# Heads in pairs on two halves of the array, stack transfers from GpSimd, and an earlier first chunk

## The edit

Paired heads, another order of halves, other issuers.

Every head takes 64 rows of a stack, and two heads share one place, the even one in rows 0 to 63 and the odd one in 64 to 127. The halves go in the order even head first half, odd head first half, even head second half, odd head second half; the raw groups of a step are issued between its two score matmuls. Stored rows have 272 numbers in place of 267. The bias load of a half follows the store of the next half's first chunk (before: of its second chunk). The stacks of the attention are issued by GpSimd between its own steps, and four half buffers take the place of two whole ones. Additions, output projection and moments of the last halves come at other steps. In the first block the first chunk is loaded and summed first, and its lags follow the first convolution. The diff, cut to its core:

```diff
+STACK = 64
 
...
+STEP = 4
 QUERIES, KEYS = 0, 1
...
+        self.STORED = 272
...
-    place = head % stack.shape[1]
+    pair, side = divmod(head, 2)
+    place = pair % stack.shape[1]
     for slot, part in enumerate(slots):
+        row = STACK * side + slot
         if only in (None, part):
-            sp.dma_start(stack[slot:STACK:STEP, place, :, :].rearrange("p x y -> p (x y)").bitcast(F32),
-                         parts[head:PARTS:s.H, which, part, :].bitcast(F32)).then_inc(loaded[place], 16)
+            sp.dma_start(stack[row:STACK * (side + 1):STEP, place, :, :].rearrange("p x y -> p (x y)").bitcast(F32),
+                         parts[head:PARTS:s.H, which, part, :].bitcast(F32)).then_inc(loaded[pair % len(loaded)][side], 16)
+
+
+def tile_rows(head):
+    return slice(STACK * (head % 2), STACK * (head % 2 + 1))
 
...
         sp.dma_start(w_in[:, :], tok_w).then_inc(w_loaded, 16)
+        load_chunk(0)
         for part in range(2):
             b = s.B // 2 * part
             sp.dma_start(x_in[:, s.B * part:s.B * (part + 1), :],
                          dram(x_own, b * s.S * s.D, [[s.D, PARTS], [PARTS * s.D, s.B], [1, s.D]]))\
               .then_inc(own_loaded[part], 16)
             if part == 0:
-                load_chunk(0)
+                for i, v in enumerate((tok_b, tok_gamma, tok_beta)):
+                    sp.dma_start(vec[:, i:i + 1], v.rearrange("(p a) -> p a", a=1)).then_inc(vec_loaded, 16)
         sp.dma_start(edge_in[:, :, :].rearrange("p t c -> p (t c)"),
                      dram(x_rest, (s.S - HALO) * s.D, [[s.S * s.D, s.OTHERS], [1, 2 * HALO * s.D]])).then_inc(edges_loaded, 16)
         load_chunk(1)
-        for i, v in enumerate((tok_b, tok_gamma, tok_beta)):
-            sp.dma_start(vec[:, i:i + 1], v.rearrange("(p a) -> p a", a=1)).then_inc(weights_loaded, 16)
...
         pe.wait_ge(w_copied, 2)
+        estimate_mean()
         transpose_x(0)
         for n in range(s.PAIRS):
             if n + 1 < s.PAIRS:
                 transpose_x(n + 1)
             convolve(n)
             if n == 0:
-                estimate_mean()
+                add_lags(0, range(SIZES[0]))
...
         turn_edges()
-        add_lags(0, range(SIZES[0]))
...
         nc.scalar.activation(w_parts[:, HIGH, :, :], w_t[:, :, :], ACT.Copy).then_inc(w_cut, 1)
-        copy_x(0)
-        copy_x(1)
-        copy_y(0)
         act.wait_ge(m_ready, 1)
         part = 1.0 / (PARTS * SIZES[0])
         nc.scalar.activation(m_rows[:, :], gram_p[0][:, 0:s.D], ACT.Copy, scale=part).then_inc(m_copied, 1)
         nc.scalar.activation(totals[:, 1:2], gram_p[0][:, s.D:s.D + 1], ACT.Copy, scale=part).then_inc(m_copied, 1)
+        copy_x(0)
+        copy_x(1)
+        high_part(0)
+        copy_y(0)
+        high_part(1)
         for n in range(2, s.PAIRS):
             copy_x(n)
             copy_y(n - 1)
-        high_part(0)
...
+        dve.wait_ge(raw_loaded[0], 16)
+        sum_steps(0, first_sum[:, :], first_summed)
         dve.wait_ge(w_cut, 1)
         nc.vector.tensor_tensor(w_parts[:, LOW, :, :], w_t[:, :, :], w_parts[:, HIGH, :, :].bitcast(F32), ALU.subtract)\
           .then_inc(w_cut, 1)
         cut_x(0)
-        dve.wait_ge(raw_loaded[0], 16)
-        sum_steps(0, first_sum[:, :], first_summed)
-        for n in range(1, s.PAIRS):
-            cut_x(n)
+        cut_x(1)
+        low_part(0)
+        sum_steps(0, sums[:, 0, :], summed)
         dve.wait_ge(edges_loaded, 16)
         dve.wait_ge(m_copied, 1)
         nc.vector.tensor_tensor(edge_in[:, :, :], edge_in[:, :, :],
                                 m_rows[0:s.OTHERS, :].unsqueeze(1).to_broadcast([s.OTHERS, 2 * HALO, s.D]), ALU.subtract)\
           .then_inc(edges_centred, 1)
-        low_part(0)
-        sum_steps(0, sums[:, 0, :], summed)
+        for n in range(2, s.PAIRS):
+            cut_x(n)
+        low_part(1)
         nc.vector.memset(pos_f[:, 0:s.SHIFT], 0.0).then_inc(pos_padded, 1)
...
-    BUFFERS = 2
+    BUFFERS = 4
...
-    RESIDUAL_BESIDE = (N - s.B, N - s.B + 3, N - s.B + 5)
+    RESIDUAL_BESIDE = (N - 10, N - 8, N - 6)
+    LAST_ADDED = (N // 2 - 5, N // 2 - 4, N // 2 - 1, N // 2)
+    MOMENTS_BESIDE = (N - 3, N - 1)
+    PROJECT_BESIDE = (N - 5, N - 3, N + 3)
...
+        def half_of(m):
+            pair, rest = divmod(m, 4)
+            return 2 * pair + rest % 2, rest // 2
+
         def step(n):
 
-            head, rest = divmod(n, s.B)
-            a, pair = divmod(rest, s.PAIRS)
+            head, a = half_of(n // HALF_STEPS)
+            pair = n % HALF_STEPS
             return head, a, (2 * pair, 2 * pair + 1)
...
                 wait_copied(sp, s.CHUNK * (c + 1))
-                head, i = divmod(c, 2 * CHUNKS)
+                half, i = divmod(c, CHUNKS)
+                head, a = half_of(half)
+                i += CHUNKS * a
                 sp.dma_start(dram(scratch, head * scratch.shape[1] + s.CHUNK * i * s.group_step(),
-                                  [[s.PITCH, s.WROWS], [s.group_step(), s.CHUNK], [1, s.WCOLS]]),
+                                  [[s.PITCH, s.WROWS], [s.group_step(), s.CHUNK], [1, s.STORED]]),
                              raw_sb[:, c % RAW_SLOTS, :, :]).then_inc(raw_stored[c % RAW_SLOTS], 16)
...
             def load_bd(half, part):
-                head, a = divmod(half, 2)
+                head, a = half_of(half)
                 for c in range(CHUNKS * half, CHUNKS * (half + 1)):
                     sp.wait_ge(raw_stored[c % RAW_SLOTS], 16 * (c // RAW_SLOTS + 1))
 
-                wait(sp, s_summed, 2 * (s.B * (head - BUFFERS) + HALF_STEPS * (a + 1)))
+                wait(sp, s_summed, 2 * HALF_STEPS * (half - 3))
                 query = s.B * s.PITCH - 1
                 first, end = s.B // 2 * part, s.B // 2 * (part + 1)
-                sp.dma_start(bd[:, head % BUFFERS, a, first:end, :],
+                sp.dma_start(bd[:, half % BUFFERS, first:end, :],
                              dram(scratch, head * scratch.shape[1] + s.TT * a * query + s.WIN - 1 + first * s.PITCH,
                                   [[query, s.TT], [s.PITCH, s.B // 2], [1, s.T]]))\
-                  .then_inc(bd_loaded[head % BUFFERS][2 * a + part], 16)
...
-            def load_queries(head):
-                wait(sp, s_ready, s.B * (head - Q_SLOTS + 1))
-                load_stack(sp, s, q_stack, parts, QUERIES, QUERY_SLOTS, head, q_loaded)
-
-            def load_keys(head):
-                wait(sp, s_ready, s.B * (head - K_SLOTS + 1))
-                load_stack(sp, s, k_stack, parts, KEYS, KEY_SLOTS, head, k_loaded)
+                  .then_inc(bd_loaded[half % BUFFERS][part], 16)
 
 
             for c in range(CHUNKS * HALVES):
                 store_raw(c)
                 half, late = divmod(c, CHUNKS)
-                if c == CHUNKS:
-                    load_keys(0)
-                    load_bd(0, 0)
-                    load_bd(0, 1)
-                elif half >= 2 and late == 1:
+                if half >= 1 and late == 0:
                     load_bd(half - 1, 0)
                     load_bd(half - 1, 1)
-                    if half % 2 == 0:
-                        head = half // 2 - 1
-                        if head + Q_SLOTS - 1 < s.H:
-                            load_queries(head + Q_SLOTS - 1)
-                        if head + 1 < s.H:
-                            load_keys(head + 1)
             load_bd(HALVES - 1, 0)
             load_bd(HALVES - 1, 1)
...
         def _(pool):
+            def load_queries(head):
+                wait(pool, s_ready, 2 * s.B * (head // 2 - Q_SLOTS + 1))
+                load_stack(pool, s, q_stack, parts, QUERIES, QUERY_SLOTS, head, q_loaded)
+
+            def load_keys(head):
+                wait(pool, s_ready, 2 * s.B * (head // 2 - K_SLOTS + 1))
+                load_stack(pool, s, k_stack, parts, KEYS, KEY_SLOTS, head, k_loaded)
+
+            load_keys(0)
+            load_keys(1)
             nc.gpsimd.memset(e_sb[:, :, :, s.T:EW], 0.0).then_inc(e_cleared, 1)
 
             nc.gpsimd.tensor_tensor(h_sb[:, :, :], h_sb[:, :, :],
                                     bo_rows[0:s.TT, :].unsqueeze(1).to_broadcast([s.TT, s.BLOCKS, s.D]), ALU.add)\
               .then_inc(h_biased, 1)
+            load_queries(2)
             for n in range(N):
+                half, first = divmod(n, HALF_STEPS)
+                pair, rest = divmod(half, 4)
+                if first == 0 and pair < s.H // 2 - 1:
+                    if rest == 0:
+                        load_queries(2 * pair + 3)
+                    if rest == 1:
+                        load_keys(2 * pair + 2)
+                    if rest == 2:
+                        load_keys(2 * pair + 3)
+                    if rest == 3 and pair < s.H // 2 - 2:
+                        load_queries(2 * pair + 4)
 
...
             def raw(q):
-                head, g = divmod(q, s.GROUPS)
+                head, a = half_of(q // HALF)
+                g = HALF * a + q % HALF
```

(101 more changed lines are left out.)

6 lines of the change are left out of this document (1 added, 5 removed).

## What the kernel has to compute

```python
def _tdnn(x, W, b, gamma, beta):                 # x: 64 x 256 x 128
    y = conv_general_dilated(x, K, VALID) + b    # 5 taps, so 252 frames remain
    mean, var = moments of y over batch and time # over all 64 sequences
    return relu((y - mean) * (gamma * rsqrt(var + EPS)) + beta)

def _L0_attn_ref(x, ...):                        # 8 heads of 16
    q, k, v = x @ Wq + bq, x @ Wk + bk, x @ Wv + bv
    p = pos_emb @ Wp + bp                        # 511 positions
    matrix_bd = rel_shift((q + pos_bias_v) @ p.T)[:, :, :, :T] * scale
    scores = (q + pos_bias_u) @ k.T * scale + matrix_bd
    return softmax(scores) @ v @ Wo + bo

h = _tdnn(x)
h = h + _L0_attn_ref(_layernorm(h))
h = h + _L0_ffn_ref(_layernorm(h))               # for these widths this returns its input
```

## Baseline

| | |
|---|---|
| time, median of 3 | 366.43 us (366.35 to 368.84) |
| the profiled execution | 369.9 us, its slowest core's span 368.0 us |
| spans of the 8 cores | 356.3 to 368.0 us |
| mean granted clock of the slowest core | 0.924 |
| busy: TensorE matmul, VectorE, ScalarE, GpSimd | 85%, 62%, 44%, 36% of the span |
| DMA | 53.77 MB, 146 GB/s over the span |

### One profiled run, no edit

One profiled execution on the slowest core, in us unless ns is written; L12 is line 12 of the kernel. 1 busy time (PEld: TensorE's weight loads), 2 busy tenths in 40 slices (PEclk: granted clock), 3 DMA queues, 4 the chain that ended last, 5 costly groups with the idle time before them and its releaser, 6 DMA issues.

```text
span 368.0 us, 5586 instructions; the slowest of 8 cores (356.3 to 368.0 us)
## 1 busy us (share of the span) xinstructions
PE 314.5 (85%) x1763; PEld 256.8 (70%) x1763; DVE 227.1 (62%) x581; ACT 162.3 (44%) x463; POOL 131.8 (36%) x92
## 2 busy tenths in 40 slices
PE   1939899899999996597574999989989999999970
PEld 1727688688888885455453888768878888888760
DVE  0304997996994004667533677737777777785453
ACT  3122417303030002686262766637767777654523
POOL 0019368116990000415032444424434444454300
PEclk9987999999999998569965999969999999999995
DMA  7830252055011000005999699995999899970004
GB/s 193 264 51 5 67 196 95 0 178 180 0 43 45 4 0 3 1 0 166 252 238 292 201 246 258 269 257 154 227 288 271 250 283 255 269 229 2 0 3 112
DMA packets 44619, 53.77 MB, mean 146 GB/s; under 512 B 4247, under 2 KB 42486, under 8 KB 43182
## 3 DMA queue, kind: packets, MB, share of 16 engines
q1 hardware_dynamic: 44590, 53.41, 53.7%
HBM read 27.76 MB, written 18.53 MB: 126 GB/s over the span
## 4 chain that ended last, share of the span: by engine, by line
PE 32%; DMA 13%; SPq 3%; DVE 2%; ACT 2%; issue 1%; ACTq 0%; DVEq 0%
PE o_p L1093 14%; PE s_p L1051 8%; DMA q_stack<-parts 6%; PE e_p L1075 6%; DMA scratch_scores<-raw_sb 4%; PE raw_p L1041 3%; DMA bd<-scratch_scores 3%; SPq L977 1%; SPq L117 1%; PE raw_p L1105 1%; ACT raw_sb L1147 1%; ACT h_sb L1181 1%; DVE stats L1228 1%; PE raw_p L1112 1%; DVE y L1223 0%
## 5 line engine op out<-in xcount | busy, mean ns | idle before, releaser
L1029 POOL TENSOR_TENSOR e_sb<-e_sb,inverse 128x504 f32<-128x504 f32 x64 | 65.7, 1027 | 107.8 <-DVE inverse L1197 107.8
L364 PE MATMUL gram_p<-x_parts 128*128 128x512 f32 x336 | 83.6, 357 | 2.8 <-DVE x_parts L541 2.8
L364 PEld LDWEIGHTS gram_p<-x_parts 128*128 128x128 f32 x336 | 62.7, 188 | 12.9 <-DVE x_parts L541 3.9
L1154 ACT ACTIVATE e_sb<-x_neg,neg_max 128x252 f32<-128x252 f32 x128 | 63.4, 501 | 17.9 <-DVE neg_max L1207 16.1
L1093 PE MATMUL o_p<-e_t,v_sb 128*32 128x128 f32 x512 | 70.4, 283 | 1.0 <-DVE y L1223 1.0
L1093 PEld LDWEIGHTS o_p<-e_t,v_sb 128*32 128x32 f32 x512 | 52.2, 112 | 11.5 <-issue 4.5
L1207 DVE CUSTOM_DVE_ANT_0 x_neg<-s_p,bd 128x252 f32<-128x252 f32 x128 | 48.3, 415 | 18.1 <-DMA bd<-scratch_scores 12.5
L305 POOL TENSOR_TENSOR x_raw<-x_raw,m_rows 128x3200 f32<-128x3200 f32 (+2 forms) x6 | 39.7, 6626 | 54.5 <-DMA x_raw<-in_x_rest 29.4
L1147 ACT ACTIVATE raw_sb<-raw_p 128x267 f32<-128x267 f32 x112 | 38.1, 391 | 46.2 <-PE raw_p L1041 46.1
L1051 PE MATMUL s_p<-k_stack,q_stack 96*128 96x256 f32 x128 | 48.6, 464 | 3.1 <-DMA k_stack<-parts 2.8
L947 DVE COPY e_t<-e_p 128x512 f32<-128x512 f32 x56 | 38.5, 687 | 15.8 <-PE o_p L1093 14.6
(11 more groups left out here) (172 smaller groups left out, 302.4 us busy)
## 6 DMA issues: line engine op xcount, KB each, us to landing
scratch_scores<-raw_sb SPq DMA_DIRECT2D x32, 534.0 KB, 7.6
bd<-scratch_scores SPq DMA_DIRECT2D x32, 504.0 KB, 7.5
x_raw<-in_x_rest SPq DMA_DIRECT2D x4, 1600.0 KB, 7.8
q_stack<-parts SPq DMA_DIRECT2D x24, 128.0 KB, 6.0
k_stack<-parts SPq DMA_DIRECT2D x24, 128.0 KB, 5.8
x_raw<-in_x_rest SPq DMA_DIRECT2D x1, 1536.0 KB, 15.0
x_in<-in_x_own SPq DMA_DIRECT2D x2, 512.0 KB, 10.7
x_raw<-in_x_rest SPq DMA_DIRECT2D x1, 768.0 KB, 8.9
```

What stands on the lines that cost most here:

```text
L364: nc.tensor.matmul(gram_p[bank][:, 0:2 * lags * s.D], high, data[:, t + lag:t + lag + lags, :, :].rearrange("p t a c -> p (t a c)"), start ...
L1029: nc.gpsimd.tensor_tensor(data, data, inverse[:, n % E_SLOTS, :].unsqueeze(2).to_broadcast([s.TT, 2, s.T]), ALU.mult).then_inc(normed, 1)
L1154: nc.scalar.activation(e_sb[:, n % E_SLOTS, a, 0:s.T], x_neg[:, n % 2, a, :], ACT.Exp, scale=-1.0, bias=neg_max[:, n % 2, a:a + 1], accum_ ...
```

## On the chip

The kernel now needs 3.1% less time.

| | before | after |
|---|---|---|
| time, median of 4 | 367.63 us | 356.85 us |
| the executions | 366.35 to 368.84 us | 354.88 to 357.07 us, and one of 370.03 us |
| ratio | | 0.969 (0.962 to 0.976) |
| the profiled execution | 369.9 us | 354.88 us |
| its slowest core's span | 368.0 us (core 3) | 353.0 us (core 4) |

The change saves about 11 us, 3.1%, and the eight cores now end within 4 us of each other.

The account below looks back on a forecast made before the run. In the attention TensorE and the DMA engines were both taken as near their limit, each soon capping the other's gain. Steps 6, waits 4 and end 1.6 us sum to 11.6, giving 354.8 us; predicted 355 us, range 342 to 367.

Parts of the forecast that it names:

- For the start I take nothing: First block, where loads and the first sum change places: no gain counted, 0 of the 11.6 us.
- The DMA limit of 261 GB/s: Attention: half a head moves 2,480 KB in 9.7 us, more than TensorE needs, so about 6 of 13 us gained.
- unless the rows of 1,088 bytes move faster: Attention stores: exception left open to counting only about half of the 13 us; no size or chance given.
- Table matmuls hidden beside the scores: Attention step of 2.37 us: their 0.25 us may disappear, 13 us at most in 52 steps.
- Waits for stacks: Third head's query stack, landing 6.53 us after issue: GpSimd issues it long before, 4 us gained.
- Two quarters' moments ahead of the end: Kernel end: moments of two quarters move ahead of the last product, 0.79 us of statistics each, 1.6 us gained.
- The loop of SyncE: Strongest way to slower: bias loads wait for stores, half a head takes 10.1 us, time 376 us; slower by over 1% 0.14.

## Looking back

### Why the forecast time was met, and most of its terms were not

The forecast was 355 us, from 11.6 us of gain; the median fell by 10.8 us, to 356.85. Two parts of the change make it: the earlier start, about 7 us, and the longer stored rows, about 4 us. With both in the old kernel, and the stacks from GpSimd, but no paired heads and the old order of halves, the time was 357.6 to 359.4 us beside 367.7 to 372.4 for the kernel before. From the first table matmul (the raw groups) to the end the eight cores needed 189.3 to 197.9 us before and 188.2 to 191.7 after: the attention of the slow cores came down to what the quick ones had, and the pairs made it no shorter than that.

- *"For the start I take nothing" (loads and the first sum change places): failed, and it is the largest term.* The prediction gave no reason for the nothing. With the first chunk loaded and summed first and its lags behind the first convolution, TensorE's waits in the first 145 us fell from 18.0 to 10.8 us, and the attention began 6.8 us sooner by the medians of eight cores, at 161.4 in place of 168.2 us. Putting the old start back into the changed kernel cost 6.4 to 7.6 us. The two longest waits that went, 6.3 us for the split samples of the convolution and 3.4 us for its loads, stand in the trace of before; a new one, for the first sum, took back 4.6 us.
- *The DMA limit of 261 GB/s, 9.7 us for half a head, so only half of the step's gain: failed, on the side that I had left open ("unless the rows of 1,088 bytes move faster").* They do: 242 GB/s at a share of 0.82 make 295 GB/s, so 2,480 KB take an estimated 8.6 us, less than four steps of 9.04. From the ninth step to the 53rd, the old kernel needs about 104 us where nothing waits. With rows of 267 its eight cores took 103.9 to 110.9 us, and 104.0 to 113.3 with the new start and the stacks from GpSimd; with rows of 272 they took 104.1 to 104.8, whoever issued the stacks. Rows of 272 alone brought the slowest of cores 4 to 7 from 365.8 to 360.2 us; the time of all eight fell by 4.2 us in one execution. Rows of 267 put back into the changed kernel cost those cores about 2 to 3.5 us.
- *Table matmuls hidden beside the scores: right, but half the step was missed.* Apart they cost 0.45 us in a step of 2.71, beside the scores nothing, step 2.26. The Trainium skill, page "TensorE: Matmul & The Clock Gate", section "The mechanism", says that tiles in different row groups of the array overlap; this trace agrees, as the two score matmuls take 0.67 us with the table matmuls beside them and 0.68 without. But the transposes that follow took 0.59 us in place of 0.44, also in the 12 steps that have no table matmuls. So a step gained 0.11 us, not 0.25, which is 4.5 us from the ninth step to the 53rd, and from there to the last scores 4.4 us were lost again. The kernel without pairs ended as early.
- *Waits for stacks, 4 us through the issue by GpSimd: the named wait went, the gain did not come.* The wait for the third head's query stack, 7.7 us of TensorE on the slowest core before, is gone after. In its place TensorE waits 6.5 us for the first bias, and the head of the attention is no shorter (35.6 to 39.2 us, before 34.7 to 36.8). The waits further on went with the rows, while SyncE still issued the stacks. With the old order, start and rows together, the issue by GpSimd leaves no gain that I can see: from rows alone to rows, start and GpSimd, cores 4 to 7 ended 6.8 us sooner, and their attention began 6.8 us sooner. No run has start and rows without it. In the new order it is needed: with SyncE the time was 367.3 to 369.7 us.
- *Two quarters' moments ahead of the end, 1.6 us: the end shrank, but the sum did not.* Behind the last scores the slowest core needed 22.2 us in place of 24.3. But from the scores of the 53rd step to the last it took 30.9 in place of 26.5, with TensorE busy throughout: about 1.7 us are the slower transposes of 12 steps, and two projections of 1.09 us each were moved in there. Together it is 53.1 us in place of 50.7.
- *The loop of SyncE, priced at 10.1 us for half a head: real, but not in this kernel.* With the stacks issued in that loop a round took 11.4 us (7.2 to 8.6 us of landing and 3.0 to 4.0 of issuing, in the forecast 7.6 and 2.5) and the time rose by 13 us. Without them TensorE was busy 130.00 of 130 us, and the bias loads one store later cost nothing, so there was room.

So the sum came out right by luck: two terms left out or held too small (start, rows) made up for three that left nothing in the total. What stays open: why the granted clock is so low in the head of the paired kernel, 0.52 to 0.58 on the eight cores, where it was 0.66 to 0.76 before. The old kernel with start, stacks and rows had 0.70 to 0.81 and a head of 31.1 to 35.4 us. How much of this belongs to the pairs and how much to the order of halves no run separates. Why the transposes are slower is open too. What the longer rows and the issue by GpSimd are each worth inside the new order is known only one at a time, not together.

### What to carry to other kernels

Price the waits ahead of a stage that TensorE must finish, even where the attention behind it is the tuned part: here 7.2 us fewer of them brought the attention 6.8 us forward. When a stage is near both TensorE's and the DMA engines' limit, look at the shape of the stored rows before reordering anything; a few unused numbers per row can be cheaper than the exact length. And when two matmuls are to share the array in halves, add up the whole step, with the full-array operations that follow, not just the matmuls that vanish.

### What the runs showed of the hardware

- A stored row of 1,088 bytes is quicker than one of 1,068 in the same kernel. The mean duration of such packets that started between 205 and 320 us, on each of the eight cores, was 64 to 80 ns before, 57 to 60 ns in the old kernel with the longer rows, 52 to 53 ns after, and 57 to 61 ns in the changed kernel with the short rows (the runs are from several chips). The Trainium skill, page "DMA: Bandwidth & Descriptors", section "How a descriptor splits into AXI transactions", counts beats of 32 bytes; by that, an estimate of mine for rows that start on a 256-byte boundary, both rows are 34 beats. The measurement decides: they don't cost the same.
- Which engine issues the 128 KB of a stack does not by itself set how soon they land. Those of GpSimd landed in 3.2 us (keys) and 4.2 us (queries) in the changed kernel and in 5.6 and 5.7 us in the same kernel with the bias loads one store later; in the old kernel with the new start they took 6.6 and 5.9 us. Those of SyncE took 5.2 and 5.8 us in the changed kernel and 5.8 and 6.0 us before.
- Transposes on the full array took 0.59 us for four behind score matmuls on 64 rows, and 0.44 us behind those on 96, at a granted clock of 1.00.
